# Writing two of four scan products transposed, so that the sum over directions reads contiguous rows

## The chip, the cores and the metric

The kernel runs on one core of one Trainium2 chip. The metric is the device time of one execution in microseconds. VectorE (DVE in the profile), ScalarE (ACT), TensorE (PE, its weight loads PEld), GpSimd (POOL) and SyncE (SP) each work through a queue of their own and meet at semaphores.

## The reference

The block takes x of 4 images, 32 x 32 pixels, 64 channels, in float32. It adds three parts to x, one after the other: a selective-scan convolution block, softmax attention over the 1024 pixels of an image, and a mixture of 8 experts of which two are taken per pixel. The change lies in the scan block. There an input u of 128 inner channels is scanned in four orders, and the four results are added in image order:

```python
xs = jnp.stack([x_flat, x_t, jnp.flip(x_flat, 1), jnp.flip(x_t, 1)], axis=1)   # x_t: rows and columns exchanged
# each order: h = h * exp(d_i * A) + (d_i * u_i) * b_i ;  y_i = sum over 16 states of h * c_i
y = ys[:, 0] + transpose(ys[:, 1]) + flip(ys[:, 2]) + transpose(flip(ys[:, 3]))
# then: y minus its mean over the channels, a norm, a gate, a projection back to 64 channels
```

The gates b, c and the step d have the same values at position i in all four orders.

## The kernel before

One image is one batch, and its tiles are 128 channels by 1024 positions. Only the first of the 16 states is scanned (the others decay within one position for these inputs; a branch, live_state and live_rows, handles the case where they don't and is not taken here). What the decayed states give is a product without memory, q, which is added through direct.

For a batch, VectorE runs this order in scan: two scans (L989, L990) into hs[0] and hs[1], then q (L992), then the products of hs[0] and hs[1] with C (L996, L997; C is a row of values in PSUM tile pA), then scans L999 and L1000 into hs[2] and hs[3] and their products (L1002, L1003). Each product overwrites its hs tile and raises the semaphore g_ready. Tiles hs[1] and hs[3] are in column order: position a * 32 + b stands for pixel (b, a).

TensorE sums the four products in PSUM tile pB in directions (L626 to L633): direction(k) multiplies a view of hs[k] by the centring matrix, in two halves of 512 columns. The view brings the product into image order: k = 0 is contiguous, k = 2 reversed, k = 1 is read with rows and columns exchanged (a step of 32 words from one element to the next), k = 3 likewise and reversed. A float32 matmul of 512 columns appears as two matmul instructions and two weight loads, so a direction is four of each. After the four, direct (L635 to L637) adds yw, which VectorE's own direct makes out of q (L1024 to L1026), and releases ScalarE's squares (L368). Then come variance, the inner norm (L1031, L1032) and the projection.

Batch 0 does this alone. After it a hand-written order of steps runs on each engine: step(b) attends and routes batch b while it scans batch b + 1. VectorE's order in a step is scan(b + 1), attended(b) (which ends in n3, L1082), direct(b + 1), gates(b) and so on. TensorE's is scores and attended(b), directions(b + 1, (0,)), attended_tokens(b), directions(b + 1, (1, 2, 3)), router_rows(b) (waits for n3), logits(b), direct(b + 1), variance(b + 1). After the third step, batch 3 is attended without a scan beside it.

Two tiles matter besides: db, the product of step and B, written by L967 and read by L971 to L975, and bu[1], written by L973 and read by scan L990. Lines that go through the helper rows of TensorE appear as L502 in the trace.

Of the kernel before, what the change touches and what calls it, by code (L numbers as in the profile page):

```python
# [12 lines left out]
ALU = mybir.AluOpType  # L13
# [20 lines left out]
def hybrid_block(nc, x, w_in, conv_w, conv_b, w_xproj, w_dt, b_dt, A_log, D_param, ln_w, ln_b, w_out,  # L34
# [4 lines left out]
    with ExitStack() as ctx:  # L39
        def sb(name, shape, dt=F32):  # L40
            return ctx.enter_context(nc.sbuf_tensor(name, shape, dt))

        def pb(name, shape):
            return ctx.enter_context(nc.psum_tensor(name, shape, F32))

        def sem(name):
            return ctx.enter_context(nc.semaphore(name))
# [55 lines left out]
        def big(name):  # L103
            return sb(name, [DI, L])
# [4 lines left out]
        db = big("db")  # L109
        bu = [big(f"bu{k}") for k in range(4)]  # L110
        hs = [big(f"hs{k}") for k in range(4)]
# [4 lines left out]
        qs = yrs = yz = q  # L116
        yw = ysq = q2
        pT = sb("pT", [P, HALF])
        marg = sb("marg", [DI, 1])
        dmin = sb("dmin", [DI, 1])  # L120
        dead = sb("dead", [DI, 1])
# [38 lines left out]
        pA, pB, pC, pD = (pb(n, [P, L]) for n in ("pA", "pB", "pC", "pD"))  # L160
# [18 lines left out]
        s = {n: sem(n) for n in names}  # L179
# [15 lines left out]
        def tr(ap):  # L195
            return ap.rearrange("d (a b) -> d b a", a=H)

        def im(ap):
            return ap.rearrange("d (a b) -> d a b", a=H)
# [7 lines left out]
        def of(t, b):  # L207
            return t[:, bass.ds(b, 1), :].rearrange("d o l -> d (o l)")

        def half(hh):  # L210
            return slice(hh * HALF, hh * HALF + HALF)
# [287 lines left out]
        def _(pe):  # L499
            def rows(dst, lhsT, src, start=True, stop=True):  # L500
                for hh in range(2):
                    last = pe.matmul(dst[:, half(hh)], lhsT, src[:, half(hh)], start=start, stop=stop)  # L502
                return last
# [98 lines left out]
            def live_rows(b):  # L602
                xab = of(xa, b)
                pe.wait_ge(s["live_ready"], b + 1)
                pe.sem_inc(s["pe_seen"], 1)
                carries = pe.value_load(live_i[0:1, 0:1], min_val=0, max_val=1)
                with pe.If(carries):
                    with pe.Fori(0, LIVE_N) as n:
                        pe.wait_ge(s["live_w"], b * LIVE_N + n + 1)
                        rows(pA, w_bn[:], xab)  # L610
                        rows(pD, w_cn[:], xab).then_inc(s["live_bc"], 1)
                    pe.wait_ge(s["live_sum"], b + 1)
                    for k in range(4):
                        direction(k, False)
                    pe.sem_inc(s["pe_seen"], 1)
                with pe.Else():
                    pe.sem_inc(s["live_bc"], LIVE_N)

            def direction(k, first):
                views = (im(hs[0][:]), tr(hs[1][:]), im(hs[2][:])[:, ::-1, ::-1], tr(hs[3][:])[:, ::-1, ::-1])  # L620
                for hh in range(2):
                    last = pe.matmul(pB[:, half(hh)], center[:], views[k][:, hh * H // 2:(hh + 1) * H // 2, :],  # L622
                                     start=first, stop=False)
                return last

            def directions(b, ks):  # L626
                for k in ks:
                    if k == 0:
                        pe.wait_ge(s["q_ready"], b + 1)
                    pe.wait_ge(s["g_ready"], 4 * b + k + 1)  # L630
                    last = direction(k, k == 0)
                    if k == 3:
                        last.then_inc(s["dir_made"], 1)  # L633

# [143 lines left out]
            directions(0, (0, 1, 2, 3))  # L778
            pe.wait_ge(s["pos_ready"], 2)
            live_rows(0)  # L780
            direct(0)
            front_pairs(B - 1)
# [11 lines left out]
            def step(b, more):  # L794
# [13 lines left out]
                attended_tokens(b)  # L808
                directions(b + 1, (1, 2, 3))
                live_rows(b + 1)  # L810
                router_rows(b)
                logits(b)
# [53 lines left out]
        def _(dve):  # L866
            def on(name, at):

                def done(ins):
                    ins.then_inc(s[name], 1)  # L870
                    dve.wait_ge(s[name], at)
                return done
# [110 lines left out]
            def scan(b):  # L983
                base = SCAN_VEC * b
                xab = of(xa, b)

                dve.wait_ge(s["decay_ready"], b + 1)
                dve.wait_ge(s["scan_vec"], base + 8)
                dve.tensor_tensor_scan(hs[0][:], decay[:], bu[0][:], 0.0, ALU.mult, ALU.add).then_inc(s["scan_vec"], 1)  # L989
                dve.tensor_tensor_scan(hs[1][:], decay[:], bu[1][:], 0.0, ALU.mult, ALU.add).then_inc(s["scan_vec"], 1)  # L990
                dve.wait_ge(s["s_made"], b + 1)
                dve.scalar_tensor_tensor(q[:], pB[:], all_dead[:], delta[:], ALU.mult,  # L992
                                         ALU.mult).then_inc(s["q_ready"], 1)
                dve.wait_ge(s["c0_made"], b + 1)
                dve.wait_ge(s["scan_vec"], base + 10)
                dve.tensor_tensor(hs[0][:], hs[0][:], pA[:], ALU.mult).then_inc(s["g_ready"], 1)  # L996
                dve.tensor_tensor(hs[1][:], hs[1][:], pA[:], ALU.mult).then_inc(s["g_ready"], 1)  # L997
                dve.wait_ge(s["bcp_ready"], b + 1)
                dve.tensor_tensor_scan(hs[2][:], decay[:], bu[2][:], 0.0, ALU.mult, ALU.add).then_inc(s["scan_vec"], 1)  # L999
                dve.tensor_tensor_scan(hs[3][:], decay[:], bu[3][:], 0.0, ALU.mult, ALU.add).then_inc(s["scan_vec"], 1)  # L1000
                dve.wait_ge(s["scan_vec"], base + 12)
                dve.tensor_tensor(hs[2][:], hs[2][:], pA[:], ALU.mult).then_inc(s["g_ready"], 1)  # L1002
                dve.tensor_tensor(hs[3][:], hs[3][:], pA[:], ALU.mult).then_inc(s["g_ready"], 1)  # L1003

                dve.wait_ge(s["live_ready"], b + 1)
                dve.sem_inc(s["dve_seen"], 1)
                carries = dve.value_load(live_i[0:1, 0:1], min_val=0, max_val=1)
                with dve.If(carries):
                    dve.wait_ge(s["dir_made"], b + 1)
                    for k in range(4):  # L1010
                        on("live_clear", 4 * b + k + 1)(dve.memset(hs[k][:], 0.0))
                    dve.sem_inc(s["dve_seen"], 1)
                    with dve.Fori(0, LIVE_N) as n:
                        live_state(b, n, xab)
                    dve.sem_inc(s["live_sum"], 1)
                with dve.Else():
                    dve.sem_inc(s["live_w"], LIVE_N)
                    dve.sem_inc(s["live_vec"], LIVE_N * LIVE_VEC)
                    dve.sem_inc(s["live_clear"], 4)
                    dve.sem_inc(s["live_sum"], 1)  # L1020
# [21 lines left out]
            def live_state(b, n, xab):  # L1042
                base = LIVE_VEC * (b * LIVE_N + n)
                us = (im(xab), tr(xab), im(xab), tr(xab))
                order = (forth, forth, back, back)
                on("live_vec", base + 1)(dve.tensor_copy(w_bn[:], wxp[:, bass.ds(n + DTR + 1, 1)].to_broadcast([DI, DI])))
                dve.tensor_copy(w_cn[:], wxp[:, bass.ds(n + DTR + NS + 1, 1)].to_broadcast([DI, DI])).then_inc(s["live_w"], 1)
                dve.wait_ge(s["live_bc"], b * LIVE_N + n + 1)
                on("live_vec", base + 2)(dve.tensor_tensor(db[:], delta[:], pA[:], ALU.mult))
                for k in range(4):  # L1050
                    on("live_vec", base + 3 + k)(dve.tensor_tensor(order[k](bu[k]), order[k](db), us[k], ALU.mult))
                dve.wait_ge(s["live_decay"], b * LIVE_N + n + 1)
                for k in range(4):
                    on("live_vec", base + 7 + k)(dve.tensor_tensor_scan(bu[k][:], decay[:], bu[k][:], 0.0,
                                                                        ALU.mult, ALU.add))
                for k in range(4):
                    on("live_vec", base + 11 + k)(dve.tensor_tensor(bu[k][:], bu[k][:], pD[:], ALU.mult))
                for k in range(4):
                    on("live_vec", base + 15 + k)(dve.tensor_tensor(hs[k][:], hs[k][:], bu[k][:], ALU.add))
# [179 lines left out]
```

## Time and profile before

| | us |
|---|---|
| median of 3 runs | 339.9 |
| lowest and highest | 339.69, 342.2 |
| the profiled execution, its own time | 341.99 |
| its span, first to last instruction | 340.3 |
| TensorE busy in it | 286.6 (84%) |
| VectorE busy | 247.1 (73%) |
| ScalarE busy | 153.6 (45%) |
| mean granted clock of TensorE, share of full speed | 0.918 |

Busy times are sums over stages that have different limits. Where an engine was waiting, and for whom, is read from the chain of waits and the timelines. A duration is that of one execution.

### The profile page before, as it was taken

Reading aid. Unit: us, or ns where it says so; the run is one execution under the profiler, and the core shown is the slowest. Engines: PE = TensorE matmul, PEld = TensorE weight load, DVE = VectorE, ACT = ScalarE, POOL = GpSimd, SP = SyncE. Lnnn points to the kernel's source line nnn. Section 1 sums busy time; section 2 is a strip of 40 time slices with the busy share of each in tenths; the row PEclk is TensorE's granted clock in tenths of the full one; section 3 lists DMA queues with packets and bytes.
Section 4 is the critical chain, followed back from the end, with each engine's and each line's share of the span. In section 5 each row is a group of like instructions: output and inputs, shape, how many; then the busy total and the mean of one; then the engine's idle time right before and its main releaser. Section 6 shows DMA issues by size and latency. Waiting matters only on the chain.

```text
span 340.3 us, 3590 instructions
## 1 busy us (share of the span) xinstructions
PE 286.6 (84%) x1055; PEld 124.7 (37%) x1055; DVE 247.1 (73%) x506; ACT 153.6 (45%) x302; POOL 16.1 (5%) x18
## 2 busy tenths in 40 slices
PE   4799998986599998878999967899998669794666
PEld 3534433332323234336323233453234236321544
DVE  7554999924569998299999975999999387404380
ACT  1648907124763501576743027666411234762132
POOL 7000300000200000002000000010000000000000
PEclk9999999999879997679999979799999769998569
DMA  6100000000000000000000000000000000000000
GB/s 187 24 0 3 0 0 0 1 0 0 1 2 0 0 2 1 0 2 1 32 0 0 0 0 0 0 0 33 0 0 0 1 0 2 31 0 0 2 0 32
DMA packets 4343, 3.02 MB, mean 9 GB/s; under 512 B 2276, under 2 KB 3432, under 8 KB 4328
## 3 DMA queue, kind: packets, MB, share of 16 engines
q1 hardware_dynamic: 4328, 2.84, 2.8%
q8 instruction: 7, 0.11, 0.1%
q14 instruction: 8, 0.07, 0.1%
HBM read 1.79 MB, written 1.05 MB: 8 GB/s over the span
## 4 chain that ended last, share of the span: by engine, by line
PE 42%; DVE 39%; issue 12%; ACT 6%; DVEq 1%; POOL 0%; POOLq 0%; ACTq 0%
PE pC L549 6%; PE pA L502 5%; PE pB L502 5%; PE pD L723 4%; PE pB L622 3%; PE pC L688 3%; PE pC L557 2%; PE pB L648 2%; DVE ln_p L1067 2%; PE pC L747 2%; DVE hs L999 2%; DVE hs L1000 2%; DVE hs L989 2%; DVE bu L975 2%; DVE q L1024 2%
## 5 line engine op out<-in xcount | busy, mean ns | idle before, releaser
L400 ACT ACTIVATE probs<-pD 128x512 f32<-128x512 f32 x64 | 37.6, 594 | 32.0 <-PE pD L679 31.6
L622 PE MATMUL pB<-hs,center 128*128 128x512 f32 x64 | 42.7, 818 | 0.0
L688 PE MATMUL pC<-probs,v 128*64 128x512 f32 x128 | 34.5, 616 | 1.4 <-ACT probs L400 1.0
L678 PE MATMUL pD<-keys_hl 128*128 128x512 f16 x64 | 24.8, 388 | 2.9 <-DVE keys_hl L1092 2.6
L723 PE MATMUL pD<-ident,xpad 128*128 128x128 f32 x128 | 21.5, 317 | 4.5 <-issue 1.9
L679 PE MATMUL pD<-keys_lh,keys_hl 128*128 128x512 f16 x64 | 24.3, 380 | 0.0
L423 ACT ACTIVATE probs<-pD 128x512 f32<-128x512 f32 x32 | 18.0, 595 | 12.9 <-PE pD L723 12.9
L1144 DVE TENSOR_TENSOR xpad<-xpad,gate 128x512 f32<-128x512 f32 x32 | 20.5, 687 | 4.1 <-PE pD L723 3.7
L723 PEld LDWEIGHTS pD<-ident,xpad 128*128 128x128 f32 x128 | 16.5, 162 | 14.1 <-issue 13.7
L549 PE MATMUL pC<-xpad,wconv_pair 128*128 128x512 f32 x48 | 21.5, 598 | 0.1
L622 PEld LDWEIGHTS pB<-hs,center 128*128 128x128 f32 x64 | 12.1, 196 | 24.8 <-issue 22.2
L277 POOL TENSOR_TENSOR bcp_t<-hs 16x1024 f32<-16x1024 f32 x4 | 10.1, 2514 | 205.9 <-DVE x L1036 175.6
L678 PEld LDWEIGHTS pD<-keys_hl 128*128 128x128 f16 x64 | 6.3, 98 | 31.4 <-ACT probs L400 18.0
L384 ACT ACTIVATE ln_l<-ln_v 128x8 f32<-128x8 f32 x8 | 1.7, 209 | 34.9 <-DVE ln_v L1073 34.9
L368 ACT ACTIVATE q<-pB 128x1024 f32<-128x1024 f32 x4 | 4.1, 1024 | 27.3 <-PE pB L502 27.3
L502 PE MATMUL pB<-q,center 128*128 128x512 f32 x16 | 12.5, 928 | 4.1 <-DVE q L1026 4.1
L747 PE MATMUL pC<-probs,expert 128*64 128x256 f32 x128 | 14.7, 382 | 0.0
L1126 DVE TENSOR_SCALAR gm<-gm 128x8 f32<-128x8 f32 x4 | 0.7, 170 | 18.1 <-ACT gm L414 18.1
L549 PEld LDWEIGHTS pC<-xpad,wconv_pair 128*128 128x128 f32 x48 | 9.0, 190 | 11.9 <-issue 11.1
L688 PEld LDWEIGHTS pC<-probs,v 128*64 128x64 f32 x128 | 6.6, 134 | 17.6 <-issue 17.5
L400 ACT ACTIVATION_READ_ACCUMULATOR probs<-pD 128x1 f32 x64 | 12.7, 198 | 0.0
L502 PE MATMUL pA<-q,mean_d 128*128 128x512 f32 x16 | 9.6, 732 | 3.3 <-ACT q L368 3.3
(204 smaller groups left out, 522.6 us busy)
## 6 DMA issues: line engine op xcount, KB each, us to landing
x_tok<-in_x_dram SPq DMA_DIRECT2D x4, 256.0 KB, 3.8
out_dram<-x SPq DMA_DIRECT2D x3, 256.0 KB, 2.0
out_dram<-x SPq DMA_DIRECT2D x2, 128.0 KB, 1.8
cw_pair<-in_L_conv_conv_w_dram SPq DMA_DIRECT2D x2, 96.0 KB
cw_last<-in_L_conv_conv_w_dram SPq DMA_DIRECT2D x1, 192.0 KB
w_in<-in_L_conv_w_in_dram SPq DMA_DIRECT2D x2, 64.0 KB
expert<-in_L_ffn_expert_w_dram SPq DMA_DIRECT2D x2, 64.0 KB
bias_blk<-in_L_ffn_expert_b_dram SPq DMA_DIRECT2D x8, 2.0 KB
```

The costliest lines, as they stand in the source:

```text
L277: pool.tensor_tensor(bcp, b16, c16, ALU.mult).then_inc(s["bcp_ready"], 1)
L400: act.activation(probs[:, m, half(hh)], pD[:, half(u % 2)], ACT.Exp, scale=KEY_SCALE ** -2, accum_out=o_s[:, m, hh:hh + 1]).then_inc(s["pr ...
L423: act.activation(xgT[:, :, j * P:j * P + P], pD[:, half(j % 2)].rearrange("d (t p) -> d t p", p=P), ACT.Copy).then_inc(s["xgT_ready"], 1)
L502: last = pe.matmul(dst[:, half(hh)], lhsT, src[:, half(hh)], start=start, stop=stop)
L549: pe.matmul(pC[:, half(hh)], wconv_pair[:, dy, :], image_rows(slice(0, P), b, hh, dy, 0), start=dy == 0, stop=False)
L622: last = pe.matmul(pB[:, half(hh)], center[:], views[k][:, hh * H // 2:(hh + 1) * H // 2, :], start=first, stop=False)
L678: pe.matmul(bank, own, keys_hl[:, half(hh)], start=True, stop=False)
L679: pe.matmul(bank, own, keys_lh[:, half(hh)], start=False, stop=True).then_inc(s["sc_made"], 1)
L688: last = pe.matmul(pC[hh * C:hh * C + C, 0:HALF], v1[:, m, 0:C], probs[:, m, half(hh)], start=m == 0, stop=m == J - 1)
L723: last = pe.transpose(pD[:, j % 2 * HALF + t * P:j % 2 * HALF + t * P + P], xg[j % (J // 2)][:, t * P:t * P + P], ident[:])
L747: last = pe.matmul(pC[k * C:k * C + C, hh * HALF:hh * HALF + 2 * P], expert[:, t, :], xgT[:, t, first * P:(first + 2) * P], start=t == 0, ...
L1144: dve.tensor_tensor(xg[j % len(xg)].rearrange("p (e c) -> p e c", e=E), n3[:, j:j + 1, :].to_broadcast([P, E, C]), gate[:, j, :].unsqueeze ...
```

## The change

The products of scans 1 and 3 are no longer written in place. They go, in image order, into two tiles that are free by then: g1 is db, g3 is bu[1]. The exchange of rows and columns thus moves from TensorE's read view to VectorE's write view. TensorE reads g1 contiguous and g3 reversed. The branch for living states keeps the old views. Scans, semaphores, their counts and the order of every queue stay.

```diff
+        g1, g3 = db, bu[1]
...
-                        direction(k, False)
+                        direction(k, False, scan_order)
...
-            def direction(k, first):
-                views = (im(hs[0][:]), tr(hs[1][:]), im(hs[2][:])[:, ::-1, ::-1], tr(hs[3][:])[:, ::-1, ::-1])
+            image_order = (im(hs[0][:]), im(g1[:]), im(hs[2][:])[:, ::-1, ::-1], im(g3[:])[:, ::-1, ::-1])
+            scan_order = (im(hs[0][:]), tr(hs[1][:]), im(hs[2][:])[:, ::-1, ::-1], tr(hs[3][:])[:, ::-1, ::-1])
+
+            def direction(k, first, views):
...
-                    last = direction(k, k == 0)
+                    last = direction(k, k == 0, image_order)
...
-                dve.tensor_tensor(hs[1][:], hs[1][:], pA[:], ALU.mult).then_inc(s["g_ready"], 1)
+                dve.tensor_tensor(tr(g1[:]), im(hs[1][:]), im(pA[:]), ALU.mult).then_inc(s["g_ready"], 1)
...
-                dve.tensor_tensor(hs[3][:], hs[3][:], pA[:], ALU.mult).then_inc(s["g_ready"], 1)
+                dve.tensor_tensor(tr(g3[:]), im(hs[3][:]), im(pA[:]), ALU.mult).then_inc(s["g_ready"], 1)
```

Here im views a tile as 32 rows of 32, and tr is the same with rows and columns exchanged.

## Rows read from the trace of the kernel before

**Rows 1.** The page, parts 1 and 4: busy time; the chain's shares.

```profile
PE 286.6 (84%) x1055; PEld 124.7 (37%) x1055; DVE 247.1 (73%) x506; ACT 153.6 (45%) x302; POOL 16.1 (5%) x18
...
PE 42%; DVE 39%; issue 12%; ACT 6%; DVEq 1%; POOL 0%; POOLq 0%; ACTq 0%
```

**Rows 2.** Chain of waits, three steps: start us, us, engine, tile, line.

```profile
117.25 2.19 DVE hs L1000
...
121.74 0.17 DVE o_d L1098
...
127.58 0.42 DVE xpad L1082
...
131.28 1.29 DVE q L1026
...
132.62 3.80 PE pB L502 x4
...
199.96 3.43 PE pB L502 x4
...
264.81 3.43 PE pB L502 x4
```

**Rows 3.** Batch 0: chain of waits, then VectorE's timeline.

```profile
56.65 10.32 PE pB L622 x16
66.97 1.72 PE pB L502 x4
...
60.00 1.21 DVE L1003 TENSOR_TENSOR hs<-hs,pA 128x1024 f32<-128x1024 f32 x1
...
64.36 1.28 DVE L1026 SCALAR_TENSOR_TENSOR q<-q,d,xa 128x1024 f32<-128x1024 f32 x1
```

**Rows 4.** Timeline of weight loads, batch 0: start us, us; in brackets the idle before.

```profile
62.51 0.19 PEld L622 LDWEIGHTS pB<-hs,center 128*128 128x128 f32 x1 [0.24 <-issue]
62.94 0.19 PEld L622 LDWEIGHTS pB<-hs,center 128*128 128x128 f32 x1 [0.24 <-issue]
...
64.21 0.21 PEld L622 LDWEIGHTS pB<-hs,center 128*128 128x128 f32 x1 [0.65 <-issue]
65.07 0.21 PEld L622 LDWEIGHTS pB<-hs,center 128*128 128x128 f32 x1 [0.65 <-issue]
```

**Rows 5.** Groups by line and shape, VectorE: busy us, mean ns, idle before.

```profile
L989 DVE TENSOR_TENSOR_SCAN hs<-decay,bu 128x1024 f32<-128x1024 f32 x4 | 9.2, 2292 | 0.3
...
L973 DVE TENSOR_TENSOR bu<-db,xa 128x1024 f32<-128x1024 f32 x4 | 7.7, 1925 | 0.0
...
L1003 DVE TENSOR_TENSOR hs<-hs,pA 128x1024 f32<-128x1024 f32 x4 | 4.9, 1214 | 0.0
L997 DVE TENSOR_TENSOR hs<-hs,pA 128x1024 f32<-128x1024 f32 x4 | 4.9, 1214 | 0.0
...
L974 DVE TENSOR_TENSOR bu<-db,xa 128x1024 f32<-128x1024 f32 x4 | 4.8, 1204 | 0.0
```

**Rows 6.** Timelines: TensorE, then one row of VectorE, step 0; last, TensorE in step 1.

```profile
119.63 8.76 PE L622 MATMUL pB<-hs,center 128*128 128x512 f32 x12
128.21 1.05 PE L705 MATMUL pD<-ident,xpad 128*64 128x128 f32 x8
129.51 2.07 PE L713 MATMUL pC<-router,xpad 64*128 64x8 f32 x16 [0.25 <-ACT xpad L410]
...
137.51 3.78 PE L502 MATMUL pA<-q,mean_d 128*128 128x512 f32 x4 [1.11 <-ACT q L368]
...
120.61 1.22 DVE L1003 TENSOR_TENSOR hs<-hs,pA 128x1024 f32<-128x1024 f32 x1
...
204.48 1.99 PE L502 MATMUL pA<-q,mean_d 128*128 128x512 f32 x4 [1.11 <-ACT q L368]
```

**Rows 7.** TensorE after long idle: timeline; then one stretch, PEclk its granted clock.

```profile
91.42 1.94 PE L664 MATMUL pB<-ident,v 128*128 128x128 f32 x8 [3.81 <-ACT zs L330]
...
316.06 1.89 PE L705 MATMUL pD<-ident,xpad 128*64 128x128 f32 x8 [5.46 <-DVE xpad L1082]
317.87 3.58 PE L713 MATMUL pC<-router,xpad 64*128 64x8 f32 x16
...
core 0: us, PE busy (x) PEld busy (x) DVE busy (x) ACT busy (x) POOL busy (x), PEclk, DMA share, GB/s
90.20:97.00 6.80, 5.58 (x14) 3.08 (x15) 2.94 (x5) 4.73 (x8) 0.00 (x0) 0.50 0.00 0
```

## The prediction

> **What bounds the kernel now.** I read four views and, for single times, the timeline. The page's first and fourth parts come first [rows 1]: TensorE is busy 84% of the span and VectorE 73%, and the chain that ended last passes through both in nearly equal shares. An edit that takes work from the one and gives work to the other can therefore go either way, and the stage decides. The stage is the scan of one batch, from its four scans to the "direct" product (L637, in the trace under the helper's line L502), which closes the sum in pB. It occurs four times: batch 0 alone (about 48 to 69 us), then batches 1 to 3, each inside a step that also attends the batch before.
>
> The second view is the chain of waits through the first step, that is batch 1 [rows 2]. The reader is to see that it stays on VectorE: scan L1000, the two products behind it, the attention tail that ends in n3 (L1082), then q's three instructions, the last of which is L1026 from 131.28 to 132.57. TensorE's direct starts at 132.62, 0.05 later. In the two later steps direct stands on the chain in the same way, at 199.96 and 264.81 [rows 2]. TensorE's directions are not on the chain there.
>
> In batch 0 the chain is another one [rows 3]: the 16 matmuls of the directions fill 56.65 to 66.97, and direct follows at once. The timeline has the end of VectorE's L1026 at 64.36 + 1.28 = 65.64. TensorE is the later by 66.97 - 65.64 = 1.33 us, or 1.28 beyond the 0.05 that a hand-over takes.
>
> The third view is the timeline of TensorE's weight loads [rows 4], one per matmul instruction. For direction 2 (contiguous, only reversed) they stand 0.42 us apart, for direction 3 (stride of 32 words) 0.86. The strided read costs TensorE a factor of two, the reversed one nothing. The fourth view, VectorE's groups by shape, is used for prices below.
>
> **The change, TensorE.** A direction is four matmul instructions (two halves, each in two passes): 4 x 0.86 = 3.4 us strided, 4 x 0.43 = 1.7 contiguous. Directions 1 and 3 become contiguous, so 3.4 us leave each batch and 13.7 us the kernel. Only batch 0 has TensorE on the path, and VectorE stands 1.28 us behind it: that is all the path can receive. In a step the freed time lies beside VectorE's work. Direction 1 starts at 119.63 as now (its product is early) and ends at 121.3; direction 3 ends about 1.7 after its product. TensorE then waits for n3, as router_rows is next in its queue.
>
> **The change, VectorE.** L997 and L1003 stay one instruction of 1024 elements each, 1214 ns now [rows 5]. Both inputs stay contiguous; the output steps 32 words per element. No row of before has such a write. The nearest is L973, the same operation and size with one input read at exactly this stride: 1925 ns, against 1204 for L974, whose operands are contiguous or reversed. That is 0.72 us more. The lower bound is that writes are buffered and the product stays at 1.21. As upper bound I take the slowest 1024-element instruction of this stage, the scan L989 with 2292 ns, that is 1.08 more. I take 0.72, as a write at that stride is nearest to a read at it.
>
> A page bears on what the trace lacks. The Trainium skill, Vector Engine (DVE) Microarchitecture Reference, section Measured stream behaviour on trn2, states that a port keeps its full rate only for runs of two or more adjacent words, and gives 1.71 ns per column for an output that hops 4 KiB at every element, against 1.054. By that, as an estimate, each product would cost 0.67 us more and the sum below would be 0.4 us smaller; no run here shows a write of this kind yet.
>
> **What queues behind.** L997 is followed on VectorE by scans L999 and L1000, products L1002 and L1003, and all that leads to L1026; VectorE has no gap there worth counting, so both additions, 1.44 us, reach L1026. In batch 0, L1026 ends at 65.64 + 1.44 = 67.08 and direct starts at 67.13 instead of 66.97: +0.16. Directions would be done before that: product 3 ends at 60.00 + 1.21 + 1.44 = 62.65 [rows 3], plus 1.7 is 64.4. In each of the three steps direct comes 1.44 later. What follows (squares on ScalarE, variance, the norm, keys, scores, the next scan's inputs) hangs on direct in series, so nothing takes the delay back. Without any effect of the clock: 0.16 + 3 x 1.44 = 4.5 us, or 8d - 1.28, where d is what one product gains in length, here 0.72.
>
> The new places add no wait: db was read last by L971 to L975 and bu[1] by scan L990, all earlier in VectorE's queue, and their next writers, in the next batch's inputs, come after inner_norm, which already waits for the sum in pB. No DMA is touched. The If branch of live_rows keeps the old views.
>
> **The clock.** In step 0 TensorE would finish the directions at about 125.0 (product 3 at 120.61 + 1.22 + 1.44 = 123.27 [rows 6], plus 1.7) and wait until n3's first half, done about where L1082's second instruction starts, at 127.58 + 1.44 = 129.0: 4.0 us idle, where it had none. After 3.81 us idle at 91.42 the granted clock was 0.50, the 1.2 GHz level, and eight transposes took 1.94 us; after 5.46 us idle at the end, router_rows and logits took 1.89 and 3.58 us, 5.4 in all to 321.45 [rows 7], against 1.05 and 2.07 at full clock [rows 6]. At the low level, logits would end at 129.0 + 5.4 = 134.4, and direct, next in the queue, would wait for that instead of for L1026 at 134.0: +0.4 per step at most. I take half, 0.2, three times: 0.6. (Direct itself runs at the low level already in all three steps, 3.4 to 3.8 us against 1.72 in batch 0 [rows 2, 3].) In batch 0 the new gap is 64.4 to 67.1; at the low level direct would take 3.4 instead of 1.72, so 0 to 1.7, and I take 0.85. The clock adds 1.45.
>
> **Sum.** 4.5 + 1.45 = 5.9 us on the profiled execution's own 341.99 us (span 340.3 and 1.7 around it): 347.9. That execution is 2.1 us above the median of the runs. One known piece of this is that variance ran at the low level in step 0, 3.78 us at 137.51 against 1.99 at 204.48 [rows 6]. Against the median: 339.9 + 5.9 = 345.8 us.
>
> **Rivals.** First, the one of the other sign: the strided write costs VectorE nothing. For it: no row of before shows a write that costs an instruction anything, the reversed one of L974 included [rows 5]. Against it: the reading side pays 0.72 at this stride. Place: L997 and L1003. Then steps keep their time and batch 0 gains 1.28: 338.6 us. By 8d - 1.28 the sign turns at d = 0.16, a product of 1.37 us; below d = 0.58 (a product of 1.8 us) the result is within 1%, which is about what a measurement of this kernel can tell from no change.
>
> Second, the write is dearer than the read. At the scan's 2.29 us the sum is 8 x 1.08 - 1.28 = 7.4, with the clock 8.8: 348.7 us. For it: nothing here excludes it; against it: the read at this very stride. The same page and section of the Trainium skill has a rule that speaks for it: an output alone stepping 24 words costs 2.50 ns per column; that would be an estimated 1.48 us more per product and some 352 us in all.
>
> Third, the clock takes more: TensorE, idle 4.0 us earlier, is late to return to 2.4 GHz, and variance runs at 3.8 instead of 2.0 in steps 1 and 2 as well. 4.5 + 3 x 0.4 + 2 x 1.8 + 1.7 = 11.0: 350.9 us. For it: the new gaps; against it: in steps 1 and 2 the clock came back during direct.
>
> That TensorE would not speed up (reversed g3) is excluded by direction 2 [rows 4], and hardly matters: at 3.4 us direction 3 would still end batch 0 at 66.1, before L1026.
>
> **How the numbers follow.** My forecast (write as dear as the read, moderate clock) has 0.68, with its own range 343.0 to 348.5: down to 4.5 less 1.8 if step 0's variance gets its full clock back, up by the clock's bounds. Free write 0.12, dearer write 0.12, clock 0.08. Slower by over 1% is above 343.3: 0.62 of the first, all of the dearer write and of the clock, 0.82. Within 1%: 0.06 and 0.09 of the free write, 0.15. Faster 0.03, the rest of the free write with a lucky clock. The range of 341.0 to 350.0 leaves out the free write and the upper part of the last two, about 0.2.
>
> **What would show it.** L997 and L1003 near 1.93 us; no two matmuls of a direction 0.86 us apart, every direction near 1.7 us; L1026 1.44 us later, counted from the first scan; in the steps a wait of L705 for L1082 near 4 us; in batch 0 direct released by L1026. A product at 1.2 us makes the forecast wrong in sign; one at 2.3 or more, or variance at 3.8 in every step, makes it too small.

## The result, and the profile after

| | before | changed |
|---|---|---|
| median, us (4 runs each) | 339.84 | 348.8 |
| lowest and highest | 339.69, 342.2 | 344.77, 353.14 |
| profiled execution, its own time | 341.99 | 344.77 |
| its span | 340.3 | 343.1 |
| mean granted clock in it | 0.918 | 0.909 |

The ratio is 1.0207, with a 95% interval of 1.0106 to 1.0309; a second measurement, of six runs, gave 1.0213 (1.0146 to 1.028). The kernel is slower by about 2%, some 7 us; the medians lie 9.0 us apart here and 5.8 in the second measurement. The times of the changed kernel spread over 8 us, and the profiled execution is its shortest, so a second profile of it is used below. The kernel before had 342.1 to 342.3 us as its median in the later measurements, so each experiment is compared by its ratio to the kernel before as it ran beside it. Ratios leave out executions more than 1.5% above the fastest of their kernel, medians do not.

On the page, parts 1 and 4, TensorE lost 9.6 us of busy time and VectorE gained 5.2, and of the chain TensorE now has 31% instead of 42 and VectorE 45% instead of 39, against [rows 1]:

```profile
PE 277.0 (81%) x1055; PEld 126.6 (37%) x1055; DVE 252.3 (74%) x506; ACT 153.9 (45%) x302; POOL 16.1 (5%) x18
...
DVE 45%; PE 31%; issue 13%; ACT 8%; DVEq 1%; POOL 0%; POOLq 0%; ACTq 0%
```

The groups by line and shape of the changed kernel (busy us, mean ns) have the two products, now L1000 and L1006, beside the strided read L976, which was L973 in [rows 5]:

```profile
L976 DVE TENSOR_TENSOR bu<-db,xa 128x1024 f32<-128x1024 f32 x4 | 7.8, 1938 | 0.0
...
L1000 DVE TENSOR_TENSOR db<-hs,pA 128x1024 f32<-128x1024 f32 x4 | 7.7, 1920 | 0.0
L1006 DVE TENSOR_TENSOR bu<-hs,pA 128x1024 f32<-128x1024 f32 x4 | 7.7, 1917 | 0.0
```

So 0.70 us more for each: a write at this stride costs what a read at it costs. Batch 0 in the timelines of TensorE and VectorE (start us, us; in brackets the idle before and its releaser) answers to [rows 3, 4]:

```profile
57.97 1.88 PE L625 MATMUL pB<-db,center 128*128 128x512 f32 x4
60.52 1.98 PE L625 MATMUL pB<-hs,center 128*128 128x512 f32 x4 [0.67 <-DVE hs L1005]
62.35 1.98 PE L625 MATMUL pB<-bu,center 128*128 128x512 f32 x4
66.70 1.98 PE L503 MATMUL pB<-q,center 128*128 128x512 f32 x4 [2.37 <-DVE q L1029]
...
65.36 1.28 DVE L1029 SCALAR_TENSOR_TENSOR q<-q,d,xa 128x1024 f32<-128x1024 f32 x1
```

All directions now take the same 1.9 to 2.0 us, their start-up included, and direct is released by VectorE's L1029, the line that was L1026. Step 0 on TensorE answers to [rows 6]:

```profile
117.72 1.88 PE L625 MATMUL pB<-db,center 128*128 128x512 f32 x4
119.47 1.98 PE L625 MATMUL pB<-hs,center 128*128 128x512 f32 x4
121.29 1.98 PE L625 MATMUL pB<-bu,center 128*128 128x512 f32 x4
127.16 1.89 PE L708 MATMUL pD<-ident,xpad 128*64 128x128 f32 x8 [3.89 <-DVE xpad L1085]
128.98 3.58 PE L716 MATMUL pC<-router,xpad 64*128 64x8 f32 x16
132.49 3.78 PE L503 MATMUL pB<-q,center 128*128 128x512 f32 x4
137.38 3.67 PE L503 MATMUL pA<-q,mean_d 128*128 128x512 f32 x4 [1.11 <-ACT q L369]
```

TensorE is done with its directions at 123.3 and idles 3.89 us until n3. Router_rows then takes 1.89 instead of 1.05 us and logits 3.58 instead of 2.07: the low level of the clock. PEclk, the granted clock, is the last but two column:

```profile
core 0: us, PE busy (x) PEld busy (x) DVE busy (x) ACT busy (x) POOL busy (x), PEclk, DMA share, GB/s
57.90:69.00 11.10, 8.06 (x19) 3.03 (x18) 10.93 (x9) 2.96 (x4) 0.00 (x0) 1.00 0.00 1
123.30:127.10 3.80, 0.00 (x0) 0.00 (x0) 3.21 (x22) 0.42 (x2) 0.00 (x0) 1.00 0.00 0
127.20:140.80 13.60, 12.49 (x32) 7.35 (x33) 6.81 (x15) 2.21 (x3) 0.00 (x0) 0.50 0.00 1
```

Direct starts without a wait behind logits, not behind VectorE. The waits of TensorE, in total, times and longest, first of the kernel before and then of the changed one:

```profile
PE pD L705 <- DVE xpad L1082: 5.9, 3, 5.5
```

```profile
PE pD L708 <- DVE xpad L1085: 16.7, 4, 5.5
```

The time TensorE gained is found again as 10.8 us of waiting ahead of router_rows.

Worked out from the timelines (starts and ends of the named instructions), the stages of the four batches that moved:

| stage, us for batch 0, 1, 2, 3 | before | changed | changed, second profile |
|---|---|---|---|
| first product to q's first instruction (VectorE) | 9.03, 15.21, 15.03, 14.93 | 10.26, 16.46, 16.28, 16.23 | 10.28, 16.44, 16.28, 16.22 |
| yw done to squares (direct) | 3.08, 3.87, 3.51, 3.50 | 2.08, 4.41, 4.41, 3.72 | 2.08, 4.37, 4.41, 4.54 |
| squares to log (variance) | 6.87, 4.89, 3.10, 3.10 | 6.87, 4.79, 3.10, 3.10 | 6.87, 3.10, 4.61, 4.69 |

The first row is the same in both profiles, 1.23 to 1.30 more in every batch, 5.0 in all; batch 0 gets 1.0 of it back in the second row. The rest of the second and third rows follows the clock and differs between executions of one program. (The first profile's span grew by only 2.8 us, less than these rows add up to, mainly because that execution lacks the low stretch that the one of before had at 90.20 to 97.00 [rows 7].)

### The profile page after: what moved, and what is told of

Its sections match the earlier page's. It is cut to its first block, busy times and chain, and to the rows that moved or that the text cites. A ratio compares the mean times of both kernels' runs of the same rounds, so it can differ in the third digit from the quotient of the medians.

```text
span 343.1 us, 3590 instructions
## 1 busy us (share of the span) xinstructions
PE 277.0 (81%) x1055; PEld 126.6 (37%) x1055; DVE 252.3 (74%) x506; ACT 153.9 (45%) x302; POOL 16.1 (5%) x18
## 3 DMA queue, kind: packets, MB, share of 16 engines
HBM read 1.79 MB, written 1.05 MB: 8 GB/s over the span
## 4 chain that ended last, share of the span: by engine, by line
DVE 45%; PE 31%; issue 13%; ACT 8%; DVEq 1%; POOL 0%; POOLq 0%; ACTq 0%
PE pC L716 4%; PE pB L503 4%; PE pA L503 3%; PE pD L726 3%; PE pC L550 3%; PE pC L691 3%; DVE hs L1003 3%; DVE hs L1002 2%; DVE hs L992 2%; DVE ln_p L1070 2%; DVE bu L978 2%; DVE db L1000 2%; PE pC L750 2%; DVE xpad L1147 2%; DVE hs L993 2%
## 5 line engine op out<-in xcount | busy, mean ns | idle before, releaser
L708 PE MATMUL pD<-ident,xpad 128*64 128x128 f32 x32 | 6.7, 380 | 16.7 <-DVE xpad L1085 16.7
L625 PE MATMUL pB<-hs,center 128*128 128x512 f32 x32 | 15.8, 615 | 2.5 <-DVE hs L1005 2.5
L369 ACT ACTIVATE q<-pB 128x1024 f32<-128x1024 f32 x4 | 4.1, 1024 | 28.0 <-PE pB L503 28.0
L716 PEld LDWEIGHTS pC<-router,xpad 64*128 64x128 f32 x64 | 13.9, 327 | 1.7 <-ACT xpad L411 1.7
L716 PE MATMUL pC<-router,xpad 64*128 64x8 f32 x64 | 14.3, 359 | 0.2 <-ACT xpad L411 0.2
```

The lines of the kernel that those rows point to most:

```text
L716: last = pe.matmul(pC[:, j * E:j * E + E], xT2[:, j * P:j * P + P], router[:], start=True, stop=True)
```

## The experiments

Two theories went in. A: the path takes VectorE's longer products in full, and the clock adds what TensorE's idling costs. B: VectorE's delay is absorbed, and the clock alone makes the loss. Others (C, D) stand at the runs that they belong to.

**TensorE's part alone.** The products go to the new tiles but contiguous; this kernel leaves the exchange of rows and columns out.

```diff
-  dve.tensor_tensor(tr(g1[:]), im(hs[1][:]), im(pA[:]), ALU.mult)
+  dve.tensor_tensor(im(g1[:]), im(hs[1][:]), im(pA[:]), ALU.mult)      # and g3 likewise
```

> The two products go to the new tiles but are written contiguously, so the exchange of rows and columns is left out and the sum is over wrongly ordered directions; TensorE reads all four contiguous. Theory A (VectorE's longer products carry about 4.5 us, the clock the rest): products back at 1.21 us, L1026's counterpart where it was before; batch 0 gains 1.3 us; TensorE still idles about 4 us ahead of router_rows (its products come earlier too), so the clock may fall there: 338.6 to 342 us. Theory B (the loss is the clock's alone, through the new idle stretch, and VectorE's 1.44 us per batch are absorbed): 345 to 348 us, as the idle stretch is the same.

Measured: 344.7 us median of 6 (339.08 to 348.76), against 342.1; the granted clock was 0.884 to 0.908. VectorE's stage was as before (9.03, 15.20, 15.02, 14.93). The median is 2.6 us above the kernel before, where A allowed 1.2 below to 2.2 above the 339.8 known then, and B 5 to 8 above. The spread is wide, though: the two fastest runs, 339.08 and 343.69, lie on either side of 342.1, and there is no ratio with an interval. A loss is therefore not shown; what is shown is that TensorE's faster reading by itself brought no gain that stands out of the spread. In the profile (343.69 us) batch 0 gets 1.0 us of it, 15.61 from the first product to the squares where it took 16.62. The steps give it back: from yw to the squares they take 0.52, 0.37 and 1.04 us more than before, and variance 1.8 more in step 1, with the clock at the low level. Step 0 on TensorE:

```profile
126.17 1.89 PE L708 MATMUL pD<-ident,xpad 128*64 128x128 f32 x8 [2.87 <-DVE xpad L1085]
127.99 3.58 PE L716 MATMUL pC<-router,xpad 64*128 64x8 f32 x16
131.50 3.78 PE L503 MATMUL pB<-q,center 128*128 128x512 f32 x4
136.39 3.66 PE L503 MATMUL pA<-q,mean_d 128*128 128x512 f32 x4 [1.11 <-ACT q L369]
```

**VectorE's part alone.** TensorE reads the new tiles at the old stride; this kernel makes the exchange twice and so leaves two directions in scan order.

```diff
-  image_order = (..., im(g1[:]), ..., im(g3[:])[:, ::-1, ::-1])
+  image_order = (..., tr(g1[:]), ..., tr(g3[:])[:, ::-1, ::-1])
```

> The products are written with the 32-word step as in the change, and TensorE reads the new tiles with the old step too (so the exchange is done twice and directions 1 and 3 are added in the wrong order). Theory A: VectorE's part alone, 4 x 1.44 less the slack of batch 0: +4.5 us, 344.3, with direction 3 taking 3.4 us and the idle stretch ahead of router_rows cut to about 2.3 us, so little more from the clock: 344 to 346 us. Theory B: with most of the idle stretch filled the loss goes: 340 to 341.5 us.

Measured: 349.26 us, ratio 1.0207 (1.0165 to 1.025), the whole loss of the change. B is out: with less idling the loss did not go. A is right in kind and 1 to 3 us too small (some 7 us where it had 4 to 6): the wait ahead of router_rows was still 0.7 to 1.3 us longer than before, and the clock fell in places that I had not priced. From batch 3's log to the end its profile took 73.2 us, that of the kernel before 68.9, the two of the change 69.0 and 68.9. In this tail it had the low level for 20.3 us, where the kernel before had it for 16.9:

```profile
core 0: us, PE busy (x) PEld busy (x) DVE busy (x) ACT busy (x) POOL busy (x), PEclk, DMA share, GB/s
...
320.50:340.80 20.30, 15.02 (x59) 11.35 (x59) 10.28 (x33) 5.82 (x11) 0.00 (x0) 0.50 0.00 1
```

**One product only.** Scan 1's product is turned, scan 3's stays.

```diff
-  dve.tensor_tensor(tr(g3[:]), im(hs[3][:]), im(pA[:]), ALU.mult)
+  dve.tensor_tensor(hs[3][:], hs[3][:], pA[:], ALU.mult)               # and tr(hs[3]) in image_order
```

> Only the product of scan 1 is written transposed and read contiguous; scan 3 stays as before. Theory A: 0.72 us per batch; batch 0 falls by about 0.5 (VectorE ends at 66.4, TensorE earlier), three steps rise by 0.72 each: +1.6 us, 341.5, plus up to 1.5 from an idle stretch of about 2.3 us: 341 to 343.5 us. Theory B: half the idle stretch, half the loss or less: 341 to 343.5 as well, but with L1026's counterpart at its old place relative to the scans.

Measured: 345.79 us, ratio 1.0129 (1.009 to 1.0167). That is 3.7 us above the kernel before by the medians, at the upper end of what both theories allowed, and 4.4 by the ratio, above it. VectorE's stage grew by 0.59 to 0.63 per batch, half of the change's, and about half of the loss came with it.

**Filling the new idle stretch.** Eight matmul instructions ahead of router_rows, in the changed kernel.

```diff
                 live_rows(b + 1)
+                for _ in range(2):
+                    rows(pD, center[:], xa[:, 0, :])
                 router_rows(b)
```

> The change as it is, and in the three steps TensorE fills its idle stretch ahead of router_rows with eight matmul instructions whose result in pD is overwritten unread (3.4 us at full clock). Theory A: the clock no longer falls ahead of router_rows; router_rows and logits are back at 1.05 and 2.0 us, direct waits for VectorE again: the 4.5 us of VectorE stay, 343 to 345.5 us, with less spread than the change's 344.8 to 353.1. Theory B: nearly all of the loss goes, 340 to 341.5 us. If the clock has no part, it stays at 348.8.

Measured: 348.75 us, ratio 1.0214 (1.0172 to 1.0256): no gain, the outcome named for a clock without a part. Yet the profile has router_rows at 1.04 and logits at 1.95 in step 0, as meant, and the clock low again in direct behind them: 3.25, 3.60 and 3.78 us in the three steps. The fill held the clock where it cost little and lost it one stage further on. This run alone settles nothing on the clock; the next filled ones do.

**The changed kernel again,** unedited.

> The changed kernel itself, unedited, beside this call's others. Theory A (VectorE's part is fixed, some 1.25 us from the first product to q's first instruction in each batch, 5.0 in all, of which batch 0 gets 1.0 back; the rest is what the clock takes on the path and varies with the execution): median 346 to 350 us, and in its profile again 1.2 to 1.3 us per batch between these two instructions, while direct, variance and router_rows differ from the first profile by 1 to 2 us each where the clock's level differs. Theory C (a fixed cost somewhere else in the kernel): a stage other than these longer in both profiles.

Measured: 348.1 us, ratio 1.0213. Its profile is of an execution of 347.41 us. The stage on VectorE is the same to 0.02 us; against the first profile it lost its time mainly in variance, which ran at the low level in steps 1 and 2, and no longer in step 0:

```profile
200.19 3.78 PE L503 MATMUL pB<-q,center 128*128 128x512 f32 x4
205.09 3.50 PE L503 MATMUL pA<-q,mean_d 128*128 128x512 f32 x4 [1.11 <-ACT q L369]
...
268.29 3.78 PE L503 MATMUL pB<-q,center 128*128 128x512 f32 x4
273.19 3.58 PE L503 MATMUL pA<-q,mean_d 128*128 128x512 f32 x4 [1.11 <-ACT q L369]
```

In [rows 6] the one at 204.48 took 1.99. No other stage is longer in both profiles, which was theory C.

**VectorE later, nothing transposed.** The kernel before with two copies that nobody reads.

```diff
   dve.tensor_tensor(hs[1][:], hs[1][:], pA[:], ALU.mult).then_inc(s["g_ready"], 1)
+  dve.tensor_scalar(db[:], xa[:, 0, :], 1.0, None, ALU.mult)           # and into bu[1] behind hs[3]'s product
```

> The kernel before, with a copy of 1024 elements (0.69 us, contiguous, into db and bu[1], read by nobody) on VectorE behind the second and behind the fourth product. Nothing is transposed, TensorE reads strided as before. Theory A (only VectorE's lateness counts, and the clock's answer to it): about 1.25 us later per batch, batch 0 hides nearly all of it, three steps 3.7, plus 0 to 4 us of clock: 344 to 349 us, like the run with both sides strided. Theory D (the strided write itself disturbs others, as by their access to SBUF): at most 343.5 us.

Measured: 346.01 us, ratio 1.0139 (1.0079 to 1.0199). The copies took 0.69 and 0.68 us, VectorE's stage grew by 1.01 to 1.20 per batch:

```profile
115.43 0.69 DVE L998 TENSOR_SCALAR db<-xa 128x1024 f32<-128x1024 f32 x1
...
122.80 0.68 DVE L1005 TENSOR_SCALAR bu<-xa 128x1024 f32<-128x1024 f32 x1
```

By the ratio that is 4.8 us, inside A's range over the kernel before and above D's bound of 3.7; by the medians it is 3.7, so this run alone leans to A without excluding D. What it shows is that contiguous work which makes VectorE later costs about two thirds of what the change costs beside it (1.0213, or 5.8 us by the medians), with no transposed access added.

**All new idle stretches filled.** The changed kernel with eight instructions ahead of router_rows, two between router_rows and logits, four ahead of batch 0's direct.

```diff
             live_rows(0)
+            rows(pA, center[:], xa[:, 0, :])
             direct(0)
...
+                for _ in range(2):
+                    rows(pA, center[:], xa[:, 0, :])
                 router_rows(b)
+                pe.matmul(pA[:, 0:HALF], center[:], xa[:, 0, 0:HALF], start=True, stop=True)
                 logits(b)
```

> The change, with TensorE's new idle stretches filled: eight matmul instructions ahead of router_rows (3.4 us), two between router_rows and logits, four in batch 0 ahead of direct, all into pA and unread. Theory A: if the clock holds, what is left is VectorE's 4.0 us, and direct at full clock in the steps gives up to 5 of it back: 339 to 345 us; if it falls behind logits all the same: 345 to 348. If the clock had no part: 348.8.

Measured: 344.01 us, ratio 1.0087 (1.0029 to 1.0146), clock 0.924 to 0.939; the unfilled change beside it had 348.1, 1.0213 and 0.882 to 0.905. Only matmuls were added, VectorE's stage is the same (10.27, 16.44, 16.27, 16.21), and 1.3% came back. That much the clock took in the changed kernel. It is not all the change's own loss, as the fill between router_rows and logits gains 0.7% in the kernel before too (the last runs below). Nor did the fill hold the clock everywhere: in its profile direct still took 3.78 and 3.56 us in steps 0 and 1, and only step 2 ran at full clock. Steps 0 and 2:

```profile
133.57 3.78 PE L503 MATMUL pB<-q,center 128*128 128x512 f32 x4 [1.05 <-DVE q L1033]
...
267.81 1.98 PE L503 MATMUL pB<-q,center 128*128 128x512 f32 x4 [0.91 <-DVE q L1033]
```

**The same fill with plain writes.** The edits of the first run and of the one just above together.

> The products written contiguously into the new tiles (the exchange left out, the sum over wrongly ordered directions, as in the run with the plain write), plus the fill of all three idle stretches. TensorE's gain alone, with the clock's loss filled up. Theory A: no VectorE cost, batch 0 gains 1.0, the clock as with the filled change: 4 to 5 us below the filled change's 344.0, so 338 to 341. If the plain write's 344.7 had another cause than the clock, it stays at 343 to 346.

Measured: ratio 0.9929 (0.9883 to 0.9974), median 341.52 against 342.06, half a us above the 338 to 341 of A and below the 343 to 346 for another cause. This run and the one above differ by the transposed writes alone: 1.0087 - 0.9929 = 0.0158, or 5.4 us of 342, where the timelines have 4 x 1.25 = 5.0. The agreement is closer than the intervals, which allow some 3 to 8 us, and by the medians it is 2.2. So nothing calls for a disturbance of others by the write (theory D), but one of a few us is not excluded. With the fill the plain write is no slower than the kernel before, but no faster than the single fill of the next runs either: no gain from TensorE's 13.7 us can be measured.

**The kernel before, filled.** The expectation of e6 is for the single fill between router_rows and logits, that of e11 for its repetition, and e10 has another two instructions between direct and variance.

```diff
                 router_rows(b)
+                pe.matmul(pA[:, 0:HALF], center[:], xa[:, 0, 0:HALF], start=True, stop=True)
                 logits(b)
                 direct(b + 1)
+                pe.matmul(pA[:, 0:HALF], center[:], xa[:, 0, 0:HALF], start=True, stop=True)   # second fill only
                 variance(b + 1)
```

> The kernel before, with one half row block of matmuls (two instructions, 0.86 us at full clock) between router_rows and logits in each step, written to pA, where nothing reads it. TensorE waits 1.0 us for VectorE behind logits there, so at full clock it is hidden. If the activity holds the clock up through logits, direct takes 1.7 instead of 3.4 to 3.8 us in the steps and 2 to 6 us go: 334 to 338. If it doesn't, logits end up to 0.5 us after VectorE: 340 to 343 us.

> The kernel before with the single fill, once more, to see whether its 338.5 against 342.3 holds: 337.5 to 340 us if so, with a mean granted clock of 0.93 against 0.918; 341 to 343 if the four low times of the last call were chance.

> The kernel before with two fills per step of two matmul instructions each (0.86 us at full clock): between router_rows and logits, and between direct and variance, where TensorE waits 1.1 us for ScalarE's squares. If activity holds the clock: as the single fill or up to 2 us less, 335 to 339 us; at the low level the second fill takes 1.7 us and delays variance by 0.6: up to 343.

Measured: the single fill 338.51 us, 0.9938 (0.987 to 1.0005), half a us above the 334 to 338 expected of a clock that holds, and again 338.51 us, 0.9932 (0.9899 to 0.9964); the double one 338.06 us against 342.06, 0.9921 (0.9893 to 0.9949), all 12 runs within 336.54 to 339.29. Step 0 of the double one on TensorE:

```profile
127.34 1.05 PE L705 MATMUL pD<-ident,xpad 128*64 128x128 f32 x8
128.23 1.02 PE L812 MATMUL pA<-xa,center 128*128 128x512 f32 x2
129.18 1.95 PE L713 MATMUL pC<-router,xpad 64*128 64x8 f32 x16
131.74 1.99 PE L502 MATMUL pB<-q,center 128*128 128x512 f32 x4 [0.61 <-DVE q L1028]
133.56 1.02 PE L815 MATMUL pA<-xa,center 128*128 128x512 f32 x2
134.84 1.98 PE L502 MATMUL pA<-q,mean_d 128*128 128x512 f32 x4 [0.26 <-ACT q L368]
```

Direct takes 1.99 us where it took 3.80 in [rows 2], variance 1.98 where it took 3.78 in [rows 6]; together 3.6 us, about what the medians show. That is step 0 alone: in steps 1 and 2 direct still took 3.4. The fill does not hold the clock in every execution either, as in the profiled one of the first single fill, of 343.29 us, direct and variance took 3.17 and 3.56 in step 0. That the second fill adds something is not shown. Work that nobody reads makes the kernel 0.8% faster than before and nearly 3% faster than the change.

## Why the prediction was right, and where it was not

The forecast of 345.8 us in a range of 341.0 to 350.0, slower by over 1% at 0.82, holds with 348.8 us. That the number lies inside owes something to the width of the range: it is 0.3 us above the forecast's own 343.0 to 348.5, and the terms given for these two bounds make 342.6 to 347.3. That it nearly equals the second rival's 348.7 is chance. The steps of the prediction:

- **Price of the write: 0.72 us, measured 0.70.** The read at the same stride was the right row to go by, and at 1.92 us the product is well under the 2.29 of the second rival. The Trainium skill, Vector Engine (DVE) Microarchitecture Reference, section Measured stream behaviour on trn2, led to an estimate of 0.67, and the trace agrees; its dearer case of 2.50 ns per column did not occur.
- **What reaches the path: 1.44 us per batch, measured 1.23 to 1.30.** VectorE's instructions overlap at their ends, and the one behind a strided write starts a little earlier in it: in step 0 from L1000's start to the next 1.77 us, from L997's in the kernel before 1.14, so 0.63 and not 0.70. A small miss.
- **Batch 0: TensorE's gain limited to 1.28, direct +0.16.** From the first product to the squares the batch went from 16.62 to 16.84 us, +0.22. Right, with VectorE as the new releaser.
- **The steps: no gain for TensorE, a wait for n3 of 4.0 us.** Measured 3.89 in step 0, 3.71 and 3.62 in the others, and in step 0 logits as the releaser of direct, 0.66 us behind VectorE (131.90 to 132.56), where up to 0.4 was reckoned.
- **The clock term, 1.45 us: the step that failed in place and size.** Its 0.85 for batch 0 did not come: after 2.37 us of idle direct still ran at full clock, 1.98 us. The 0.2 per step were too small: direct's stage took 0.54, 0.90 and 0.22 more in one profile and 0.50, 0.90 and 1.04 in the other. And variance, 1.5 and 1.6 us more in steps 1 and 2 of the second profile (and 1.8 less in step 0), was in the sum at nothing; it stood only in the third rival, with a chance of 0.08. That rival is in part what the second profile shows. Of the about 7 us, VectorE has 5.0 less batch 0's 1.0; by that account some 3 are the clock's, by subtraction only. The fills agree loosely: the filled change (1.0087) is 1.6% above the kernel before with the single fill (0.9932), where it was 2.1% without; the difference, some 2 us, has an interval wider than itself.
- **The free write** (first rival) is not shown to give 338.6: the plain write without the fill had 344.7 us as its median, 339.08 at best, and in its profile the clock took back more than batch 0's gain. I had priced that rival without a clock term.

What stays open is why the loss of the run with both sides strided is as large as the whole change's, although TensorE idles less there. Its profile has 4.2 us of it behind batch 3's log, where the clock was low for longer, but one profile doesn't show that this is so in every execution.

## What to carry to other kernels

Before work is moved from an engine that looks busiest to another, ask of each stage which of the two is released last: here TensorE, busy 84% of the span, had 1.3 us to give, and VectorE, busy 73%, handed all of its addition to the path in all three steps. The transposing float32 access cost the engine that made it, on either side: 0.43 us more per matmul instruction on TensorE [rows 4], 0.70 per product on VectorE. So it belongs to the engine with slack in that stage. Where TensorE is made faster and then has to wait, look at its granted clock behind the wait: here router_rows and logits went from 3.1 to 5.5 us.

## What was not expected of the hardware

A strided float32 write on VectorE, 32 words a step, cost 0.70 us more per 1024 elements than a contiguous one, the strided read 0.72. More surprising was that matmuls which nobody reads pay: two instructions of 0.5 us per step, placed between light work (transposes, and matmuls of 8 columns) and direct, kept the granted clock at 2.4 GHz through direct in step 0 of two profiles (1.00 from 127.3 to 136.8 us with the double fill) and were worth 0.7%, four 0.8%. Eight of them ahead of the light work only, in the changed kernel, bought nothing: the clock fell after it all the same, with direct at 3.25 to 3.78 us. The Trainium skill, TensorE: Matmul & The Clock Gate, section Part 1: The HAM clock gate, has activity release a throttle that is otherwise on; the traces agree in that the twice filled kernel had 0.922 to 0.948 as its mean granted clock, the kernel before 0.899 to 0.933, and the unfilled change 0.882 to 0.909.
